# Transformer layer on eight cores: which engine forms the down weights' block sums, and when

**Profiler page.** One profiled execution on the slowest core, in us unless ns is written; L12 is line 12 of the kernel. 1 busy time (PEld: TensorE's weight loads), 2 busy tenths in 40 slices (PEclk: granted clock), 3 DMA queues, 4 the chain that ended last, 5 costly groups with the idle time before them and its releaser, 6 DMA issues.

```text
span 1964.7 us, 26157 instructions; the slowest of 8 cores (1935.7 to 1964.7 us)
## 1 busy us (share of the span) xinstructions
PE 1822.8 (93%) x9228; PEld 821.2 (42%) x9228; DVE 958.9 (49%) x1335; ACT 413.8 (21%) x691; POOL 337.8 (17%) x424
## 2 busy tenths in 40 slices
PE   5667989888669999999999999999999999999999
PEld 5533434333224444444444444444444334444444
DVE  7997724101112465665666556656552465421243
ACT  5742012101000003222222222222221251000000
POOL 4057864402200000000000000000001011111110
PEclk9888999998878889999999999999999999999999
DMA  9999966699983556877877877877668596789675
GB/s 158 159 144 132 154 138 103 125 192 155 166 179 97 160 121 129 142 125 130 143 127 134 144 129 134 143 132 130 105 103 132 80 279 205 155 212 202 212 162 170
DMA packets 128654, 291.72 MB, mean 148 GB/s; under 512 B 27024, under 2 KB 59792, under 8 KB 117136
## 3 DMA queue, kind: packets, MB, share of 16 engines
q0 software_dynamic: 63552, 192.96, 59.2%
q1 hardware_dynamic: 60048, 88.43, 17.6%
q10 hardware_dynamic: 4928, 8.65, 1.5%
HBM read 378.60 MB, written 58.72 MB: 223 GB/s over the span
## 4 chain that ended last, share of the span: by engine, by line
PE 75%; DMA 15%; POOL 5%; issue 2%; another core or an unknown queue 1%; ACT 1%; DVE 0%; SPq 0%; ACTq 0%; POOLq 0%; DVEq 0%
PE pp L1301 37%; PE pp L1479 20%; PE pp L1261 7%; DMA arena<-w2H 7%; DMA arena<-wvH 3%; PE pp L1246 3%; PE pp L1217 3%; DMA arena<-xT 2%; DMA ws_scratch<-arena 2%; POOL arena L299 1%; POOL arena L302 1%; POOL arena L304 1%; PE pp L1430 1%; POOL arena L294 1%
## 5 line engine op out<-in xcount | busy, mean ns | idle before, releaser
L1301 PE MATMUL pp<-arena 128*128 128x512 bf16 x3360 | 736.3, 379 | 3.0 <-ACT arena L582 2.0
L1301 PEld LDWEIGHTS pp<-arena 128*128 128x128 bf16 x3360 | 323.8, 98 | 399.4 <-issue 17.6
L1479 PE MATMUL pp<-arena 128*128 128x512 bf16 x1792 | 392.1, 379 | 0.7 <-DVE arena L918 0.7
L1479 PEld LDWEIGHTS pp<-arena 128*128 128x128 bf16 x1792 | 172.8, 98 | 217.8 <-issue 13.6
L1217 PE MATMUL pp<-arena 128*128 128x512 bf16 x768 | 171.4, 385 | 14.3 <-ACT arena L560 14.3
L1246 PE MATMUL pp<-arena 128*128 128x512 bf16 x512 | 130.6, 423 | 50.0 <-DMA arena<-wvH 50.0
L1261 PE MATMUL pp<-arena 128*128 128x512 bf16 x512 | 134.4, 436 | 0.0
L876 DVE TENSOR_TENSOR arena<-arena,pp 128x512 f32<-128x512 f32 x90 | 61.5, 684 | 124.7 <-PE pp L1301 124.6
L1217 PEld LDWEIGHTS pp<-arena 128*128 128x128 bf16 x768 | 75.3, 99 | 108.8 <-issue 22.9
L1246 PEld LDWEIGHTS pp<-arena 128*128 128x128 bf16 x512 | 53.9, 106 | 126.4 <-issue 87.2
L871 DVE TENSOR_TENSOR arena<-arena,pp 128x512 f32<-128x512 f32 x90 | 61.6, 684 | 84.2 <-PE pp L1301 84.2
(11 more groups left out here) (134 smaller groups left out, 1794.5 us busy)
## 6 DMA issues: line engine op xcount, KB each, us to landing
arena<-w2H POOLq DMA_DIRECT2D x128, 256.0 KB, 12.9
ws_scratch<-arena SPq DMA_DIRECT2D x128, 256.0 KB, 9.9
arena<-w1H POOLq DMA_DIRECT2D x32, 1024.0 KB, 11.3
arena<-w3H POOLq DMA_DIRECT2D x32, 1024.0 KB, 8.4
arena<-ws_scratch POOLq DMA_DIRECT2D x64, 512.0 KB, 4.8
arena<-w2H POOLq DMA_DIRECT2D x48, 512.0 KB, 14.2
arena<-xT POOLq DMA_DIRECT2D x32, 512.0 KB, 51.7
arena<-wvH POOLq DMA_DIRECT2D x16, 512.0 KB, 32.6
```

The source lines that it names most:

```text
L1301: mm = e.matmul(dst, wts[:, c, :], mov[:, c, :], start=(k in (1, 2, 5) and c == 0), stop=(c == 7), skip_group_check=True)
L1479: return e.matmul(bank[bank_set(o, s) + tc], src[:, tc * 128:(tc + 1) * 128], w2_sb[stream_index(o, s, q) % 8][:, c, :], start=(s in (0, 1 ...
```

**Old kernel.**

| what | us |
|---|---|
| median of 3 runs | 1962.4 |
| the profiled execution | 1966.21 |
| its span on the slowest core, core 0 | 1964.7 |
| spans of the 8 cores, core 0 to 7 | 1964.7, 1960.0, 1945.5, 1951.3, 1946.2, 1939.9, 1939.9, 1935.7 |
| mean granted TensorE clock of the cores | 0.956, 0.955, 0.968, 0.971, 0.970, 0.969, 0.970, 0.976 |
| TensorE busy on core 0 | 1822.8 (93%) |
| GpSimd busy on core 0 | 337.8 (17%) |
| line 1207, first half, core 0 | from 130.9 to 188.9 |
| line 1207, second half, core 0 | from 292.1 to 325.8 |
| line 1246 (value stage), core 0 | from 419.0 to 599.5, 512 matmuls, mean 423 ns |
| line 1261 (output projection), core 0 | 134.24 for 512 matmuls; on cores 3 and 7 110.67 |
| one iteration of gate and up, core 0 | 25.07 |
| load of one 256 KB tile of W2, median to landing | 12.9 |

**Reference program.**

```python
def attn(h):                                  # h = layernorm(x)
    q, k = h @ Wq.T, h @ Wk.T                 # rank 64, the same scores for all 16 heads
    a = softmax(q @ k.T)
    v = h @ Wv.T
    return (a @ v) @ Wo.T
def ffn(h):                                   # h = layernorm(x)
    hidden = silu(h @ W1.T) * (h @ W3.T)      # 2048 -> 8192
    hidden = fwht(hidden)                     # Walsh-Hadamard over 8192
    return hidden @ W2.T                      # 8192 -> 2048
x = x + attn(layernorm(x))
x = x + ffn(layernorm(x))
```

**Change tried.** GpSimd forms no more sums; it only issues the loads. VectorE forms those of all 32 units: 13 beside A times y (three behind the normalisation, five between the row maxima and row sums of the first half, five behind these), 2 behind the row sums of the second half, 2 in the value stage, and 15 beside gate and up, one whole unit in every second iteration. The sets of tiles lie in other memory. A second temporary of line 602 becomes such a tile, so the two copies there share one buffer. In the tail of gate and up, the first burst of Hadamard matmuls comes later: from the middle of the up product of the seventh unit to the gate product of the eighth.

```diff
-T_SETS = [0, 1, 2] * 3 + [0, 1, 0, 1, 0, 1, 0] + [4, 5, 6, 7] * 2 + [3] * 8
-NT_A = 16
-NT_V = 24
+T_SETS = [2, 0, 1, 2] + [0, 1] * 4 + [0] + [3, 4] + [5, 6] + [7] * 15
+NT_A = 13
+NT_E = 15
+NT_V = 17
...
# pool_program
-                if u < 2:
-                    e.wait_ge(s_K, 28)
-                elif u == 2:
+                if u < 3:
                     e.wait_ge(s_K, 32)
                 elif u == NT_A:
+                    e.wait_ge(s_ay, 28)
+                elif u == NT_E:
                     e.wait_ge(s_lred, 16)
+                elif u == NT_V:
+                    e.wait_ge(s_xst[0], 48)
+                    e.wait_ge(s_xst[1], 48)
                 elif t_turn(u) >= 1:
                     e.wait_ge(s_tst[i], 64 * t_turn(u))
...
-            load_t(0)
-            load_t(1)
-            load_t(2)
             for u in range(NT_A):
-                t_sums(u)
-                if u >= 1:
-                    later = [v for v in range(u + 1, NT_A) if T_SETS[v] == T_SETS[u - 1]]
-                    if later:
-                        load_t(later[0])
+                load_t(u)
...
             load_wv(2)
             load_wv(3)
+            load_t(NT_A)
+            load_t(NT_A + 1)
             for i in range(4, 16):
                 if i == 6:
                     e.wait_ge(s_ay, 32)
                 e.wait_ge(s_v, i - 3)
                 load_wv(i)
-                if i == 6:
-                    load_t(NT_A)
-                    load_t(NT_A + 1)
-                if 7 <= i <= 12:
-                    load_t(NT_A + i - 5)
+                if i == 7:
+                    load_t(NT_E)
+                if i == 11:
+                    load_t(NT_E + 1)
...
-                if m >= 3 and m % 3 == 0 and (m - 3) // 3 < NT - NT_V:
-                    load_t3((m - 3) // 3)
+                if m >= 2 and m % 2 == 0 and NT_V + (m - 2) // 2 < NT:
+                    load_t(NT_V + (m - 2) // 2)
# dve_program
+            def t_sums(u):
+                b11, b12, b22, b21 = tb[T_SETS[u]]
+                e.wait_ge(s_tld[T_SETS[u]], 64 * t_turn(u) + 64)
+                e.tensor_tensor(b11, b12, b11, ALU.subtract).then_inc(s_tbd, 1)
+                e.tensor_tensor(b12, b22, b12, ALU.subtract).then_inc(s_tbd, 1)
+                e.wait_ge(s_tbd, 4 * u + 1)
+                e.tensor_tensor(b22, b22, b11, ALU.subtract).then_inc(s_tbd, 1)
+                e.wait_ge(s_tbd, 4 * u + 3)
+                e.tensor_tensor(b21, b21, b22, ALU.subtract).then_inc(s_tbd, 1)
+
+            for u in range(3):
+                t_sums(u)
             for k in range(8):
                 for m in range(4 * k, 4 * k + 4):
                     row_max(M1 + m, 4 + m // 8, m % 8, 4 + m % 4)
                 l_reduce(0, k)
+                if k in (1, 2, 3, 5, 7):
+                    t_sums({1: 3, 2: 4, 3: 5, 5: 6, 7: 7}[k])
+            t_sums(8)
             max_row(1, 5)
             l_inverse(0)
+            for u in range(9, NT_A):
+                t_sums(u)
             for k in range(8):
                 l_reduce(1, k)
+            t_sums(NT_A)
             l_inverse(1)
-            for u in range(NT_A, NT_V):
...
+            t_sums(NT_A + 1)
+            for u in range(NT_E, NT_V):
+                t_sums(u)
...
                 if m + 1 < NM:
                     g_sums(m + 1)
-                if m >= 2 and m % 3 == 2 and (m - 2) // 3 < NT - NT_V:
-                    t_sums((m - 2) // 3)
-                if m >= 3 and m % 3 == 0 and (m - 3) // 3 < NT - NT_V:
-                    t4_sum((m - 3) // 3)
+                if m % 2 == 1 and NT_V + m // 2 < NT:
+                    t_sums(NT_V + m // 2)
# pe_program, tail of gate and up
                 for c in range(16):
-                    if v == 7 and c == 7:
-                        evicted(0)
-                        burst(1)
+                    if v == 7 and c == 4:
+                        e.wait_ge(s_sc, 64 * NM)
+                        e.wait_ge(s_sct[0], 128)
+                        e.wait_ge(s_h1e, 4 * NM + 4)
+                        burst(0)
...
-                    if v == 6 and c == 8:
-                        e.wait_ge(s_sc, 64 * NM)
-                        e.wait_ge(s_sct[0], 128)
-                        e.wait_ge(s_h1e, 4 * NM + 4)
-                        burst(0)
...
+                    if v == 7 and c % 6 == 0:
+                        evicted(c // 6)
+                        burst(c // 6 + 1)
```

More of the change, by code:

```diff
@@ L80, in build_program @@
         pacc = sb("pacc", [128, 512], F32)
-        lo_f = [pacc[:, :], sb("lo1", [128, 512], F32)[:, :]]
+        lo1 = sb("lo1", [128, 512], F32)[:, :]
+        lo_f = [pacc[:, :], lo1]
         ar = sb("arena", [128, 202 * KB], U8)
@@ L118, in build_program @@
         hs = [carve(R1 + (24 + 4 * i) * KB, BF16, 4, 512) for i in range(2)]
-        tb = [[carve(R2 + off * KB + 2 * k * KB, BF16, 1024) for k in range(4)] for off in (8, 0, 24)]
-        tb.append([carve(off, BF16, 1024) for off in (R3 + 8 * KB, R0 + 110 * KB, R0 + 118 * KB)])
-        tb += [[carve(R1 + (8 * i + 2 * k) * KB, BF16, 1024) for k in range(4)] for i in range(4)]
+        tb = [[carve(off + 2 * k * KB, BF16, 1024) for k in range(4)]
+              for off in (R2 + 8 * KB, R2, R2 + 24 * KB, R0 + 72 * KB, R0 + 80 * KB, R1, R1 + 8 * KB)]
+        tb.append([carve(off, BF16, 1024) for off in (R3 + 8 * KB, R0 + 110 * KB, R0 + 118 * KB)]
+                  + [lo1.bitcast(BF16)])
         kf = carve(R3, BF16, S)
@@ L207, in build_program @@
         s_tb = sem("s_tb")
-        s_tbv = sem("s_tbv")
-        s_tbf = sem("s_tbf")
+        s_tbd = sem("s_tbd")
         s_tst = sems("s_tst", 8)
@@ L294, in load_t @@
                     e.dma_start(out=tb[i][k], in_=t_part(w2H, u)[src, :, :]).then_inc(s_tld[i], 16)
[L296 to L304, removed]
-            load_t(0)
-            load_t(1)
-            load_t(2)
-            for u in range(NT_A):
-                t_sums(u)
-                if u >= 1:
-                    later = [v for v in range(u + 1, NT_A) if T_SETS[v] == T_SETS[u - 1]]
-                    if later:
-                        load_t(later[0])
[L316 to L327, removed]
+            for u in range(NT_A):
+                load_t(u)
             def load_wv(i):
@@ L377, in pool_program @@
                             in_=w3H[m, :, :]).then_inc(s_w3[m % 2], 16)
-                if m >= 4 and m % 3 == 1 and (m - 4) // 3 < NT - NT_V:
-                    load_b21((m - 4) // 3)
             for n, (o, s, q) in enumerate(STREAM):
@@ L401, in load_xb, with store_t @@
                             in_=xT[ic, :, :]).then_inc(s_xb[ic % 3], 16)
[L403 to L407, removed]
+            def store_t(u):
                 for k in range(4):
-                    store_t(u, k, s_tb, 4 * u + k + 1)
+                    e.wait_ge(s_tbd, 4 * u + k + 1)
+                    e.dma_start(out=t_part(ws_dram, u)[k, :, :], in_=tb[T_SETS[u]][k]
+                                ).then_inc(s_tst[T_SETS[u]], 16)
+            for u in range(NT_E):
+                store_t(u)
             e.wait_ge(s_ay, 32)
@@ L412, in sp_program @@
                 load_xb(ic)
-            for u in range(NT_A, NT_V):
[L414 to L417, removed]
+            for u in range(NT_E, NT_V):
+                store_t(u)
+            for i in (5, 6):
+                e.wait_ge(s_tst[i], 64)
             for ic in range(NI):
@@ L437, in sp_program @@
             for m in range(NM):
-                if m >= 2 and m % 3 == 2 and (m - 2) // 3 < NT - NT_V:
-                    n = (m - 2) // 3
-                    for k in range(3):
-                        store_t(NT_V + n, k, s_tbf, 4 * n + k + 1)
-                if m >= 3 and m % 3 == 0 and (m - 3) // 3 < NT - NT_V:
-                    n = (m - 3) // 3
-                    e.wait_ge(s_tbf, 4 * n + 4)
-                    e.dma_start(out=t_part(ws_dram, NT_V + n)[3, :, :], in_=tb[3][0]).then_inc(s_tst[3], 16)
+                if m % 2 == 1 and NT_V + m // 2 < NT:
+                    store_t(NT_V + m // 2)
                 e.wait_ge(s_h1e, 4 * m + 2)
@@ L561, in act_program @@
             for i in range(16):
+                if i == 4:
+                    e.wait_ge(s_tst[3], 64)
+                if i == 8:
+                    e.wait_ge(s_tst[4], 64)
                 e.wait_ge(s_v, i + 1)
@@ L601, in lo_copy @@
                 e.wait_ge(s_h, 8 * m + (8 if tt == 0 else 4))
-                e.copy(lo_f[tt], bank[6]).then_inc(s_lo, 1)
+                e.wait_ge(s_h1e, 4 * m + (2 if tt == 0 else 0))
+                e.copy(lo_f[0], bank[6]).then_inc(s_lo, 1)
             def tail_silu(v):
@@ L611, in tail_lo_copy @@
                 e.wait_ge(s_h1e, 4 * m)
+                if m == NM:
+                    e.wait_ge(s_tst[7], 64 * (NT - NT_V))
                 for j in range(2):
@@ L665, in act_program @@
             h2_evict(0)
-            h2_evict(1)
             tail_silu(7)
-            h2_evict(2)
-            h2_evict(3)
```

(18 more changed lines are left out.)

**Effect.** Faster: a run takes 4.7% less time than it did.

The change makes the kernel faster: 1867.45 us, the median of 4 runs, against 1961.7 us for the kernel before, run beside it; the ratio is 0.9525, with a 95% interval of 0.9479 to 0.9572. In some executions of either kernel one die shows a lower clock and the time is longer (2186.38 us once after the change); the medians hold them, the ratios and intervals are of the others alone. The forecast was 1845 us, in a range of 1822 to 1880.

The account below looks back on a forecast made before the run. TensorE was taken to set the end throughout, the change acting where it waits. 1962 - 22 - 14 - 62 - 10 - 2 + 2 = 1854 us, put at 1845 because cores agree less well; range 1822 to 1880.

Parts of the forecast that it names:

- The value stage falls from 180.5 us; 62 us were counted.: Value stage: most of the 50.0 us wv wait goes; at full clock about 110.7 us; 62 of 70 us counted.
- the two reasons given: Value stage: wv and wo loads no longer queue behind GpSimd's last sums; six of eight units leave the stage.
- The normalisations lose their GpSimd company: 22 us.: First half of line 1207 (A times y): without GpSimd's sums, 33.7 us instead of 58, about 22 us won.
- The eviction waits go: 14 us.: A times y: TensorE's 14.3 us waiting for evictions held up by the last stores of sums goes, 14 us won.
- the sums at the start: Start of A times y: sums added on VectorE, which mostly waits there, counted as a loss of 2 us.
- The projection: 10 us.: Projection: core 0 may fall from 134.2 to 110.7 us, but cores 3 and 7 have that already; 10 us counted.
- Fifteen units beside gate and up cost nothing.: Gate and up: 15 units instead of 8, 19 us more VectorE work in 750 us, no loss counted.
- The first burst of Hadamard matmuls comes later: 2 us.: Tail of gate and up: the later burst returns about 2 us.
- The way to a slower kernel that the prediction named: Ten later units: VectorE waits 12.9 us before each, holding up row maxima and TensorE; 1974 us; slower by over 2%: 0.01.

**Why the prediction was right, and which step of it failed.**

The main cause: six of the eight units that were loaded, summed and stored in the value stage left it. That stage alone became 69.9 us shorter, of 102.1 us between the slowest cores. With all sums on VectorE but eight units put back there, the kernel took 1942.1 us instead of 1867.5 and waited 41.5 to 51.8 us for wv again. With the value stage kept clear and the first thirteen units' sums given back to GpSimd, in the sets of tiles and with the early first loads of before, it took 1870.5 us, within the uncertainty of the change (ratios 0.9560 and 0.9525, intervals that overlap). So for the slowest core, which sets the time, it matters little which engine subtracts beside A times y; what matters is in which stage the units move. On the mean of the cores the engine does count: their spans average 1864.4 us with these sums on GpSimd and 1853.4 us without.

The total came close in part by luck, as misses offset each other: up to the value stage 27 us less was won than counted (7.2 of 34, between the slowest cores), in the value stage 8 us more and in the projection 14 us more. The sum came to 1854 us, and the 9 us from there to the forecast of 1845 had no term behind them; 1867.5 us were measured.

Point by point:

- *The value stage falls from 180.5 us; 62 us were counted.* Right, and a little low: it takes 110.5 us, 512 matmuls with no wait at a clock of 1.00. Of the two reasons given, only one carried it. The other, that wv and wo no longer queue behind GpSimd's last sums, is not supported: issued early, with eight units back in the stage, wv still came late; issued at 325.6 us, behind GpSimd's thirteen units, it came in time. Even where GpSimd's thirteen units ended so late that wv and wo were issued at 374.5 us, as late as before the change (373.1 us on core 0), TensorE waited 3.3 us for wv and not 50.0. That kernel's 1912.9 us come of two other waits, of 32.5 us for an eviction and 29.1 us for VectorE, and the second gave the wv loads time.
- *The normalisations lose their GpSimd company: 22 us.* Right in the stage, and on the mechanism: 30 of them take 21.84 us instead of 54.02, and the first half of A times y ends 22 us earlier. GpSimd's sums are what slowed them: put back ahead of the run, they made it 53.73 us. On the slowest core most of the gain did not reach the value stage, for the next reason.
- *The eviction waits go: 14 us.* This step failed: TensorE's waits for ScalarE to clear its results, held up by the last stores of sums, did not go. They are 19.5 us on the slowest core after the change (on the mean of the eight cores 12.2, before 18.8), and a new wait for the last row maximum, held up by a unit's tiles, takes 7.1 us. The stretch up to the value stage became 7.2 us shorter between the slowest cores and 21.4 on the mean, where 34 were counted (22 for the normalisations, 14 for the evictions, less 2 for the sums at the start). Its end carries the last of the thirteen units, the loads of two more, 8 MB of wo and 2 MB of wv; the DMA share from 300 us on is 0.96, where it was 0.67 before, and a TensorE that comes sooner meets the last units unfinished. The stores of the last one took 54.0 us to land behind the wo loads. Holding the wo loads back until these stores had landed brought eight of them from 34.6 to 6.7 us and ended the eviction waits, but 9.0 to 17.8 us of waits for wv took their place (1869.3 us). Leaving out four of the thirteen units ended the eviction waits with no new one: the value stage began 34.4 us earlier than before on the mean of the cores, as much as was counted, and the kernel took 1848.9 us. The change itself had moved the first wo loads from 374 to 306 us, ahead of the last stores (before, the sixteen stores issued from 300 to 412 us landed in 2.7 us at the median); the sum had no term for that and treated TensorE's waits as if nothing lay behind them.
- *The projection: 10 us.* Undersized for the profiled pair: 134.2 to 110.5 us, 23.7 us. The low clock (0.81) that made it long before was on two cores only, and the slowest was one of them; no run shows what brings it.
- *Fifteen units beside gate and up cost nothing.* Right: no new wait, at a DMA share of 0.91 instead of 0.75.
- *The first burst of Hadamard matmuls comes later: 2 us.* About right: its wait of 2.5 us is gone on the slowest core, and the whole from gate and up on is 1.3 us shorter.

The way to a slower kernel that the prediction named, VectorE holding up TensorE for a whole landing at each of ten late units, showed itself once, with 7.1 us on the slowest core, not ten times. VectorE did stand 194.1 us in all for its tiles, but TensorE's list has no other such wait for it.

What stays open: how much of the last 20 us a better order of loads could win. Holding wo back also left the DMA engines partly idle (a share of 0.80 from 300 to 390 us), so those runs don't settle that. Nor do the runs part two readings of the main cause: the bytes of the eight units, or the place of their loads between those of wv in GpSimd's queue. And leaving out four units took away their bytes and shortened the chain of loads, sums and stores at once.

**What to carry to other kernels.**

Before counting a wait as won, look for what the faster engine meets next: in a stretch where the DMA engines stand near a share of 1.0, a gain in compute can come back as a later wait, as on the slowest core here. Move side traffic out of the stage whose weights arrive just in time, into one where it can hide; here seven more units beside gate and up cost nothing. To judge an engine's work, change the engine and the timing of its chain apart: the same sums on GpSimd gave 1912.9 us in one arrangement and 1870.5 us in another.

**What the runs showed of the hardware.**

GpSimd's sums and VectorE's normalisations keep each other back, and whichever is at work first has the better of it. With the normalisations already running, GpSimd's first sum took 13.56 us instead of 2.11 and ended about 2 us behind the last of them; with GpSimd 0.17 us ahead, the thirty took 53.73 us instead of 21.83. The rows of the normalisations in the kernel before show how they got through: two in 8.7 us while GpSimd was summing, ten in 6.8 us while it waited for a load (stretch, us, VectorE busy and count, TensorE's clock, DMA share, GB/s).

```profile
152.90:161.60 8.70, 8.70 (x2) 0.73 0.95 187
```

```profile
173.00:179.80 6.80, 6.80 (x10) 0.68 1.04 172
```

The Trainium skill, page "SBUF — State Buffer", section "Who interferes with whom", puts it in a sentence: "Issue order, not op shape, decides who blocks." The two arrangements above agree with it, 53.73 against 21.83 us.

While loads and stores waited side by side after the change, the two DMA queues moved nearly as many packets: 250 of the software queue (the loads) and 232 of the hardware queue (the stores) in the same 8 us, but 0.99 against 0.41 MB. At that pace the eight stores of two units, 2 MB, need about 40 us (2 / 0.41 x 8), an estimate that fits the landings of 34.6 and 54.0 us. The Trainium skill, page "DMA: Bandwidth & Descriptors", section "Queues, rings and completion order", has each engine go round its queues a packet at a time, and these counts agree.

In the kernel before, the granted clock stood at a constant 0.81 (of 2.4 GHz, between its two levels) all through the projection on cores 0 and 1, with TensorE busy without a gap, while cores 2 to 7 had 1.00; before it fell, TensorE had been waiting on and off in the value stage on all eight. It rose again on cores 0 and 1 as gate and up began. With the waits of the value stage back (eight units in it), all eight cores did the projection at 1.00. So such waits don't bring it every time, and no run here shows what does. Once all eight were in gate and up, every core had 1.00.
